# Two groups to a PSUM bank, 34 matmuls a slot, twelve rooms and stores in four cuts, in a two-layer graph network

### What is the reference?

```python
def _L0_gnn_ref(feat, weight, src, dst, etypes):
    h_src = feat[src]
    for r in range(num_rels):
        mask = etypes == r
        msg = msg + h_src * mask[:, None].astype(feat.dtype) @ weight[r]
    return jax.ops.segment_sum(msg, dst, num_segments=feat.shape[0])

def _L1_gnn_ref(x, edge_index, edge_attr, W_l, b_l, W_r, W_e, b_e):
    row, col = (edge_index[0], edge_index[1])
    agg = jax.ops.segment_sum(x[row], col, num_segments=N)
    cnt = jax.ops.segment_sum(jnp.ones((row.shape[0],), x.dtype), col, num_segments=N)
    out = agg / jnp.maximum(cnt, 1.0)[:, None] @ W_l + b_l + x @ W_r
    e = edge_attr @ W_e + b_e
    return out + jnp.zeros_like(out).at[col].set(e)

h = jnp.maximum(_layernorm(x, axis=-1), 0.0)
x = x + _L0_gnn_ref(h, L0_gnn_weight, src, dst, edge_type_16)
h = jnp.maximum(_layernorm(x, axis=-1), 0.0)
x = x + _L1_gnn_ref(h, edge_index, edge_attr_16, ...)
```

### What was edited?

A PSUM bank holds two groups side by side (a "fill"); a fill's results are reduced when both are done, and a new fill begins when the one two before it has ended two slots earlier. At most 34 matmuls of groups go into a slot instead of 26. A late group needs 14 known tiles up to slot 525 and 7 after that, instead of 21, 14 and 7. Twelve rooms replace six, and a load takes the room used least recently. A row of counts is stored in four transfers in successive slots instead of one.

```diff
-    EACH, MOST_TILES, ROOM_TILES, STORE_SLOTS, LOAD_SLOTS = 26, 28, TB, 4, 3
-    ROOMS, ROOM_SB = 6, -(-ROOM_TILES * P // K)
+    EACH, MOST_TILES, ROOM_TILES, STORE_SLOTS, LOAD_SLOTS = 34, 28, TB, 5, 3
+    STORE_CUTS = 4
+    ROOMS, ROOM_SB = 12, -(-ROOM_TILES * P // K)
...
-                if len(mults) >= 2 and mults[-2]["end"] + 2 > c:
+                open_fill = fills and "end" not in fills[-1]
+                if not open_fill and len(fills) >= 2 and fills[-2]["end"] + 2 > c:
                     break
...
-                    least = 3 * TB if c < SLOTS - 65 else 2 * TB if c < SLOTS - 20 else TB
+                    least = 2 * TB if c < SLOTS - 100 else TB
...
                     if not can or not ROOM_SB * NG + LOAD_SLOTS <= c < SLOTS - AHEAD - 2:
+                        if open_fill:
+                            fills[-1]["end"] = c
                         break
...
+                if not open_fill:
+                    fills.append({"mults": []})
+                mults[-1].update(fill=len(fills) - 1, half=len(fills[-1]["mults"]))
+                fills[-1]["mults"].append(len(mults) - 1)
...
+                if m["half"] == 1:
+                    fills[-1]["end"] = c
...
+        able = [q for q in range(ROOMS) if load_slot[i] >= (q // 6 + 1) * ROOM_SB * NG]
+        q = min(able, key=lambda q: last_in.get(q, -1))
...
         def mult_bank(k):
-            return ps[:, 5 + k % 2, 0:3 * D]
+            at = mults[k]["half"] * 3 * D
+            return ps[:, 5 + mults[k]["fill"] % 2, at:at + 3 * D]
...
-            def store_counts(b):
-                sp.wait_ge(FU["out"], (b + 1) * UB)
-                if b >= 2:
-                    sp.wait_ge(cstored[b % 2], stores_of(b))
-                sp.dma_start(counts_of(b, early[b] * TB, NT),
-                             cblk_f[:, b % 2, early[b] * TB * P:]).then_inc(cstored[b % 2], 16)
+            def store_counts(b, i):
+                t0, t1 = (early[b] * TB + (NT - early[b] * TB) * j // STORE_CUTS for j in (i, i + 1))
+                if i == 0:
+                    sp.wait_ge(FU["out"], (b + 1) * UB)
+                    if b >= 2:
+                        sp.wait_ge(cstored[b % 2], stores_of(b))
+                sp.dma_start(counts_of(b, t0, t1), cblk_f[:, b % 2, t0 * P:t1 * P]).then_inc(cstored[b % 2], 16)
...
-                    if c in full_at:
-                        store_counts(full_at.index(c))
+                    for i in range(STORE_CUTS):
+                        if c - i in full_at:
+                            store_counts(full_at.index(c - i), i)
...
-                        if k >= 2:
-                            pe.wait_ge(FE["parts"], k - 1)
+                        if m["fill"] >= 2 and m["half"] == 0:
+                            pe.wait_ge(FE["parts"], fills[m["fill"] - 2]["mults"][-1] + 1)
...
             def mult_result(k):
-                dve.wait_ge(FE["done"], k + 1)
+                dve.wait_ge(FE["done"], fills[m["fill"]]["mults"][-1] + 1)
...
-                    for k, m in enumerate(mults):
-                        if c == m["end"] + 1:
-                            mult_result(k)
+                    for fill in fills:
+                        if c == fill["end"] + 1:
+                            for k in fill["mults"]:
+                                mult_result(k)
```

More of the change, by code:

```diff
@@ L126, in gnn_two_layers @@
     assert all(early[b] for b in range(first_early, NT)) and max(early) < NB
-    EACH, MOST_TILES, ROOM_TILES, STORE_SLOTS, LOAD_SLOTS = 26, 28, TB, 4, 3
-    ROOMS, ROOM_SB = 6, -(-ROOM_TILES * P // K)
+    EACH, MOST_TILES, ROOM_TILES, STORE_SLOTS, LOAD_SLOTS = 34, 28, TB, 5, 3
+    STORE_CUTS = 4
+    ROOMS, ROOM_SB = 12, -(-ROOM_TILES * P // K)
     HEAD, HEAD_WHOLE = 5, 3
     done = [0] * NT
-    mults = []
+    mults, fills = [], []
     mults_at = [[] for c in range(LAST)]
@@ L163, in gnn_two_layers @@
                 done[m["b"]] = m["t1"]
+                if m["half"] == 1:
+                    fills[-1]["end"] = c
     for b, k in early_mult.items():
-        assert full_at[b] < mults[k]["end"] <= full_at[b] + 6 and mults[k]["end"] + 1 < mid_at[b // TB]["pend"]
+        assert full_at[b] < mults[k]["end"] <= full_at[b] + 6 and fills[mults[k]["fill"]]["end"] + 1 < mid_at[b // TB]["pend"]
+    assert all(fill["end"] + 1 < LAST for fill in fills)
     late_mults = [k for k, m in enumerate(mults) if not m["early"]]
@@ L174, in gnn_two_layers @@
                     late_load_at[c - LOAD_SLOTS].append(late_piece[k, t])
+    room_of, room_use, before_in, last_in = [], [], [], {}
+    load_slot = {i: c for c in range(SLOTS) for i in late_load_at[c]}
+    for i in range(len(late_pieces)):
+        able = [q for q in range(ROOMS) if load_slot[i] >= (q // 6 + 1) * ROOM_SB * NG]
+        q = min(able, key=lambda q: last_in.get(q, -1))
+        room_of.append(q)
+        before_in.append(last_in.get(q))
+        room_use.append(sum(r == q for r in room_of))
+        last_in[q] = i
     PIECE = NT // 2
@@ L302, in gnn_two_layers @@
         rooms = [work[:, i * S * K + h * ROOM_TILES * P // 2:i * S * K + (h + 1) * ROOM_TILES * P // 2].bitcast(BF16)
-                 .rearrange("p (t n) -> p t n", n=P) for h in range(2) for i in range(3)]
+                 .rearrange("p (t n) -> p t n", n=P) for h in range(ROOMS // 3) for i in range(3)]
         red2 = wrel_flat[:, P:2 * P].rearrange("p (b d) -> p b d", b=2)
@@ L438, in stores_of @@
         def stores_of(b):
-            return b // 2 * 16
+            return b // 2 * STORE_CUTS * 16
         def added(s):
@@ L850, in load_piece @@
                     h = (i - WORK_PLACES) // 2
-                    sp.wait_ge(cstored[h], NT // 2 * 16)
+                    sp.wait_ge(cstored[h], stores_of(NT))
                     sp.wait_ge(FE["done"], early_mult[NT - 2 + h] + 1)
@@ L873, in load_room @@
                 b, t1 = mults[k]["b"], min(t0 + ROOM_TILES, mults[k]["t1"])
[L874 to L878, removed]
-                else:
-                    room_read(sp, i - ROOMS)
-                sp.dma_start(rooms[i % ROOMS][:, 0:t1 - t0, :].rearrange("p t n -> p (t n)"),
-                             counts_of(b, t0, t1)).then_inc(roomed[i % ROOMS], 16)
+                sp.wait_ge(cstored[b % 2], stores_of(b + 2))
+                q = room_of[i]
+                if before_in[i] is None:
+                    used = (q // 6 + 1) * ROOM_SB
+                    sp.wait_ge(got[0][NG - 1], used * 16 * G)
+                    sp.wait_ge(LY[0]["attr_used"], used * NG + 1)
+                    sp.wait_ge(LY[0]["oh"], used * NG)
+                else:
+                    room_read(sp, before_in[i])
+                sp.dma_start(rooms[q][:, 0:t1 - t0, :].rearrange("p t n -> p (t n)"),
+                             counts_of(b, t0, t1)).then_inc(roomed[q], 16)
             with sp.If(dense > 0):
-                for c in range(-NG, SLOTS):
+                for c in range(-NG, SLOTS + STORE_CUTS - 1):
                     if c % NG == 1 and c // NG + 1 < S:
@@ L891, in _ @@
                         load_x(sp, c // NG)
-                    if c in full_at:
-                        store_counts(full_at.index(c))
-                    if c >= 0:
+                    for i in range(STORE_CUTS):
+                        if c - i in full_at:
+                            store_counts(full_at.index(c - i), i)
+                    if 0 <= c < SLOTS:
                         for i in late_load_at[c]:
@@ L1249, in mult_slot @@
                             if q == 0:
-                                pe.wait_ge(roomed[i % ROOMS], (i // ROOMS + 1) * 16)
-                            weights = rooms[i % ROOMS][:, q, :]
+                                pe.wait_ge(roomed[room_of[i]], room_use[i] * 16)
+                            weights = rooms[room_of[i]][:, q, :]
                         mm = pe.matmul(mult_bank(k), weights, y3d[:, t, :], start=(t == m["t0"]), stop=(t == m["t1"] - 1))
```

### What did one profiled run look like?

How to read it: one execution, slowest core, us unless ns; L and a number is a source line. 1 busy time by engine, 2 the same in 40 slices (tenths; PEclk the granted TensorE clock), 3 DMA queues, 4 the chain that set the end, 5 groups by cost and what they waited for, 6 DMA issues and landing times.

```text
span 4511.3 us, 82679 instructions
## 1 busy us (share of the span) xinstructions
PE 3021.0 (67%) x23397; PEld 2434.8 (54%) x23398; DVE 3458.2 (77%) x17440; ACT 2101.3 (47%) x6549; POOL 3147.1 (70%) x3230
## 2 busy tenths in 40 slices
PE   5835566555656666566666776767767777777799
PEld 2333444444444454454554555656656666666699
DVE  6546787787777887788887888888888888888823
ACT  3624554454554554445544555445454544545400
POOL 2277777777777777777777777777777777777700
PEclk9956676667767787787887888888989989988999
DMA  7724333333334243342343424423433333332289
GB/s 235 316 64 130 125 95 121 118 105 98 106 115 150 78 146 96 113 124 79 119 137 97 147 81 116 126 81 106 123 92 114 107 89 107 106 94 71 72 343 380
DMA packets 281567, 577.35 MB, mean 128 GB/s; under 512 B 92970, under 2 KB 192970, under 8 KB 269226
## 3 DMA queue, kind: packets, MB, share of 16 engines
q1 hardware_dynamic: 166350, 458.09, 28.4%
q0 software_dynamic: 101568, 105.81, 11.6%
q10 hardware_dynamic: 13200, 8.11, 0.8%
HBM read 335.74 MB, written 248.81 MB: 130 GB/s over the span
## 4 chain that ended last, share of the span: by engine, by line
POOL 56%; issue 18%; PE 12%; DMA 7%; DVE 3%; ACT 0%; POOLq 0%; SPq 0%; DVEq 0%; ACTq 0%
POOL msg L779 55%; DMA msg<-rel_table,arena 7%; PE ps L520 6%; PE ps L1268 4%; POOL wrel L770 1%; PE ps L1252 1%; PE ps L1157 1%; DVE batch L1559 0%; PE ps L1194 0%; DVE batch L1558 0%; DVE onehot L538 0%; DVE msg L1376 0%; DMA arena<-counts 0%; DVE arena L1558 0%; DVE arena L1559 0%
## 5 line engine op out<-in xcount | busy, mean ns | idle before, releaser
L779 POOL DMA_INDIRECT msg<-rel_table,arena x3125 | 3048.0, 975 | 953.7 <-issue 920.5
L987 ACT CAST arena<-ps 128x392 bf16<-128x392 f32 x3136 | 1328.5, 511 | 2012.1 <-PE ps L1194 1994.4
L520 PE MATMUL ps<-onehot,msg 128*81 128x128 f32 x6250 | 1083.1, 336 | 1124.7 <-DMA msg<-rel_table,arena 1069.5
L520 PEld LDWEIGHTS ps<-onehot,msg 128*81 128x81 f32 x6250 | 921.4, 191 | 1230.3 <-DMA msg<-rel_table,arena 1094.3
L1559 DVE TENSOR_SCALAR batch<-iota_h,wrel 128x196 bf16<-128x196 bf16 x4312 | 1243.4, 293 | 0.0
L1558 DVE TENSOR_SCALAR batch<-iota_h,wrel 128x128 bf16<-128x128 bf16 x4312 | 1166.8, 273 | 1.3 <-PE ps L1194 1.3
L538 DVE TENSOR_SCALAR onehot<-iota_w,arena 128x128 f32<-128x128 f32 x3125 | 685.6, 300 | 543.4 <-PE ps L520 541.9
L1194 PE MATMUL ps<-batch 128*128 128x196 bf16 x4312 | 762.4, 287 | 185.8 <-DVE batch L1559 91.8
L997 ACT ACTIVATE msg<-attr,arena 128x16 f32<-128x16 f32 x3125 | 680.0, 316 | 69.3 <-PE ps L520 56.3
L1252 PE MATMUL ps<-arena 128*128 128x192 bf16 x7238 | 687.4, 253 | 0.0
L1252 PEld LDWEIGHTS ps<-arena 128*128 128x128 bf16 x7238 | 634.6, 101 | 6.9 <-issue 0.5
(11 more groups left out here) (148 smaller groups left out, 1135.4 us busy)
## 6 DMA issues: line engine op xcount, KB each, us to landing
arena<-counts SPq DMA_DIRECT2D x458, 224.0 KB, 4.4
rel_table<-arena SPq DMA_DIRECT2D x98, 512.0 KB, 3.3
msg<-rel_table,arena POOLq DMA_INDIRECT x3125
counts<-arena SPq DMA_DIRECT2D x10, 3136.0 KB
arena<-counts SPq DMA_DIRECT2D x28, 896.0 KB, 12.3
attr<-in_edge_attr SPq DMA_DIRECT2D x125, 200.0 KB
counts<-arena SPq DMA_DIRECT2D x8, 2688.0 KB
arena<-counts SPq DMA_DIRECT2D x31, 672.0 KB, 10.8
```

What stands on the lines that cost most here:

```text
L520: mm = pe.matmul(ps[0:rows, bank, 0:WIN], msg[:, k, 0:rows], onehot[:, k, :], start=(k == 0), stop=(k == K - 1))
L779: pool.indirect_dma_start(msg[:, k, 0:D], None, table0, bass.IndirectOffsetOnAxis(ap=idx[:, c // NG, k:k + 1].bitcast(U32), axis=0)).then_ ...
L987: nc.scalar.copy(cblk[:, h, :, u * WU * WD:(u + 1) * WU * WD].rearrange("p t (w d) -> p w t d", d=WD), unit_cols(b, u).rearrange("p w (t d ...
```

### How long did it take before?

| | before |
|---|---|
| median of runs | 4508.33 us |
| profiled execution, its own time / span | 4513.18 / 4511.3 us |
| PE, DVE, ACT, POOL busy | 3021.0, 3458.2, 2101.3, 3147.1 us |
| granted TensorE clock, mean | 0.815 |
| DMA moved | 577.35 MB, mean 128 GB/s |
| gathers (L779) | 3125, 975 ns each |
| matmuls of counts with y: L1252 in the slots / L1268 after them | 7238 / 2366 |

### What was expected?

Bound for most of the span by GpSimd issuing gathers, then a load-and-multiply tail; 53 to 69 us from moved matmuls, less some 10 us, a few us credited to cut stores: 4450 us, 8 times in 10 between 4410 and 4485.

### Did it help?

The edit saved 1.0% of the run time.

| | before | after |
|---|---|---|
| median | 4514.81 us (4501.88 to 4528.78) | 4457.98 us (4445.82 to 4478.87) |
| profiled execution, its own time / span | 4513.18 / 4511.3 us | 4478.87 / 4477.1 us |
| PE, DVE, ACT, POOL busy | 3021.0, 3458.2, 2101.3, 3147.1 us | 3038.2, 3540.2, 2082.6, 3157.4 us |
| matmuls of counts with y: slots / after them | 7238 / 2366 | 7847 / 1757 |
| groups reduced late | 148 | 284 |

The ratio of the times is 0.9899 (95% interval 0.9872 to 0.9925): 46 us faster, between 34 and 58. The two medians of four runs each are 57 us apart, near the end of that interval; what follows goes by the ratio, which carries the interval. Nearly the same bytes are moved and the same 9604 matmuls of counts with y are done; 609 of them were moved from the tail, the stretch behind the last gather, into the slots.

The account below looks back on a forecast made before the run.

Parts of the forecast that it names:

- the slots are bound by GpSimd issuing gathers: From 300 to 4290 us GpSimd's 904.2 us of idle are nearly all issue gaps; it waited only 31.4 us for products.
- VectorE would keep up: In the slots, condition for matmuls put there to have room: VectorE, busy 165.11 of 200 us, keeps up.
- The way to a slower kernel: In the slots, added evictions and denser loads hold up each gather by 2%: 80 us against 55 gained, about 4535 us.
- How many matmuls move: From the tail into the slots: 600 to 770 matmuls moved, 1600 to 1750 left, worth 53 to 69 us.
- The price of a tail matmul: From 4300 to 4511 us, after the gathers: about 0.089 us a matmul.
- What is lost again because less work hides the last batch's chain and the pieces are small: In the tail, some 10 us taken off the gain, with one reduce of 357 ns for each of 98 rows.
- the tail is loading and multiplying: After the gathers, about 215 us of only loading counts back and multiplying: DMA share 0.92 to 0.96, 2366 matmuls.
- the stores in four cuts bring a few us at most: In the slots, cutting the stores in four may smooth the gathers' landing; credited with only a few us.
- The chance of 0.70 for more than 1% faster: Whole kernel: 0.70 faster by over 1%, 0.26 within 1%, 0.04 slower by over 1%.

### Why was the prediction right?

The main cause: 609 matmuls of counts with y left the stretch behind the last gather (the tail), where each one costs 0.083 us of the end, for the slots, where GpSimd's gathers set the pace and the matmuls cost nothing that shows. The tail fell from 222.1 to 175.7 us, 46.4 us; the ratio of the times, 0.9899, makes 46 us (34 to 58).

- **That the slots are bound by GpSimd issuing gathers** held. Between one gather and the next GpSimd sits idle for 0.3 us, before and after; the median gather takes 945 and 947 ns. Its waits for products add up to 31.4 us before and 41.8 after, none longer than such a gap of 0.3 us. With the new plan TensorE still waits 1000 us for rows.
- **That VectorE would keep up** held. It got 136 more late groups to reduce (those multiplied from tiles loaded back) and 82 us more to do (3458.2 to 3540.2), and its busy time between 4000 and 4200 us rose from 165.11 to 181.15 us, yet it still waited 479.2 us for the gathers' products (505.2 before): it had the idle time for the added work. The way to a slower kernel, 2% more for each gather, did not come: the mean gather went from 975 to 978 ns, 0.3%. The time by the ratio and the tail's length fell by nearly the same amount for the whole change (46 and 46.4 us), for the shared bank alone (23 and 20) and for the new plan without the rooms and cuts (51 and 48), though the intervals of the ratios, some 8 to 12 us either way, are wider than these differences. By single profiles the stretch from first to last gather ranges from 4045 to 4083 us over the six kernels, and by 16 us between two kernels whose slots are the same (4072.6 and 4056.4); a price in the slots of ten us or so can't be told from that, and stays open.
- **How many matmuls move** was estimated at 600 to 770 with 1600 to 1750 left; 609 moved and 1757 were left, at the low edge.
- **The price of a tail matmul** was mis-sized: 0.089 us, the length from 4300 us to the end over the count. That length also holds waits for loads and reduces. With most of the bytes of the tail's loads left out the matmuls ran 0.0825 us apart, so 609 are 50 us, not 54. The Trainium skill, in "TensorE: Matmul & The Clock Gate", section "Wait — 56ns, not 53.3ns?", gives columns over 2.4 GHz plus about 2.5 ns for matmuls back to back, which makes an estimate of 82.5 ns for 192 columns; this trace agrees, at a granted clock of 1.00 (the 2.4 GHz level).
- **What is lost again because less work hides the last batch's chain and the pieces are small** was put at some 10 us, and it was 4: 50 us of matmuls against 46.4 us of tail. The reason was in part another one, too: the reduces that the forecast named as a cost took less of TensorE's time than before (2.7 us of idle became 0.7), and the idle time for loads grew from 1.3 to 4.4 us. Behind one of these waits, of 2.60 us, the granted clock fell to 0.50 (the 1.2 GHz level), which an estimate from the matmuls in equal windows (31 and 52 in 4 us) puts at another 1.7 us. The chain puts 19.7 us down to loads (12.0 before), but TensorE works through part of those pieces; leaving out the loads' bytes gave 10 us of tail back.
- **That the tail is loading and multiplying** was right without saying which sets the pace. The DMA engines, at a share of 0.88 to 0.97, did not: with most of the bytes left out and the share at 0.19 the tail was only 10 us shorter. TensorE's spacing did.
- **That the stores in four cuts bring a few us at most** held, and the rooms are no different. With rooms and cuts but the old plan the kernel took 4511.11 us, ratio 0.9987 (0.9972 to 1.0002); with the new plan, six rooms and whole stores 4471.07 us, ratio 0.9886 (0.9867 to 0.9904). Of the plan, the shared bank alone (26 a slot, the old rule on known tiles) moves 287 matmuls and took 4495.25 us, ratio 0.995 (0.993 to 0.997); 34 a slot and groups begun earlier bring the other half, and no run parts these two.

The errors in part cancelled: too many matmuls at too high a price (some 61 us in the middle of the estimate, 50 measured) against too large a deduction (10 us, 4 measured). 55 us were forecast, 46 measured. So the path and the mechanism held, but that the forecast time came within 8 us of the measured median is in part luck. The chance of 0.70 for more than 1% faster is neither borne out nor refuted: the ratio is 1.0% faster, with an interval from 0.75 to 1.3%.

### What carries over to other kernels?

When one engine's issue rate paces a long stretch, as GpSimd's did here, look for work that fits into the other engines' idle time there: here it cost nothing that could be measured. Its worth is what it costs where it comes from: count the instructions that leave the end and multiply by their back-to-back spacing there, not by the end's length over its count. When a change has several parts, put each back alone and time it: here the rooms and the cut stores looked like enablers and carried nothing that could be measured. A DMA share near one doesn't show that the transfers set the pace; shrink them and see whether the stretch shortens. And a wait can cost more than its idle time: of the 10 us that the smaller loads gave back, 5.7 had been idle time and 4.3 busy time (150.2 to 145.9 us for the same 1757 matmuls), of which some 1.7 us at a lower clock behind one wait of 2.60 us.

### What did the hardware show that was not expected?

The pace of the gathers hardly changed with what ran beside them: over the six kernels, with 7238 to 7847 matmuls of counts with y in the slots, VectorE busy for 3458 to 3542 us and rows stored whole or in four parts, the median gather stayed between 944 and 947 ns and the gap at 0.3 us. What differs between the profiles is a few long gathers (the longest 4.6 to 9.3 us, the mean 969 to 980 ns): the gathers' total runs from 3028.6 to 3063.3 us, and these 35 us make most of the 38 us by which the stretch from first to last gather differs. A list of waits doesn't show them, since they stand in the gathers' own durations; what makes them long stays open. The Trainium skill, in "DMA: Bandwidth & Descriptors", section "Latency and other measured facts", gives about 1 us for the first byte of a transfer that GpSimd issues; no run here measures that, and the pace of successive ones here is 1.25 us (945 ns and a gap of 0.3 us). And pieces that a chain of waits names after a transfer (19.7 us here) can be twice what shrinking the transfers gives back (10 us).
